# Graph layer and expert layer on one core: the zeros of a sums table issued in eight pieces from ScalarE's queue, and 14 instead of 11 steps of the neighbour loop fed by SyncE

## The chip, the cores and the metric

The kernel runs on one core of one Trainium2 chip. The metric is the device time of one execution in microseconds (us), lower is better. The engines are named as in the profile: PE (TensorE), DVE (VectorE), ACT (ScalarE), POOL (GpSimd) and SP (SyncE, which here only issues transfers). SPq, PEq and DVEq are the instruction queues of these engines.

## The reference

```python
x = x + gnn(layernorm(x), weight, gamma, beta, edge_weight, src, dst)     # x: 6250 x 256 float32
x = x + ffn(layernorm(x)[None], ...)[0]
# gnn: support = x @ hamilton(weight); out = segment_sum(edge_weight * support[src], dst)   (100000 edges, sorted by dst)
#      batch norm over the nodes, tanh
# ffn: h = x @ W_gat; an attention softmax over 131072 edges (unsorted) and self loops, summed by destination;
#      scores -> top 2 of 4 experts; out = sum of gate * (gelu(x @ W1 + b1) @ W2 + b2)
```

## The kernel before, in words

The program has five stages, and each engine has its instructions in a fixed order; they meet at semaphores.

1. **Start.** x is loaded and normalised, and stored to `x1_d` in DRAM.
2. **Neighbour loop**, 782 steps `k` of 128 edges each. For each step the 128 source rows (1 KB each) come from `x1_d`. For 771 steps (`BY_POOL`) POOL does it with one indirect transfer (L751) into one of 32 slots of `rows` (tile regC); PE waits for a group of eight at a time, and POOL starts a group of eight when the steps that used those slots are through: the first of index i waits for index i-25. For 11 steps (`BY_SP`: 96, 160, ... 736, every 64th) SP does it, row by row: eight times it loads 16 indices into registers (L593) and issues 16 transfers of one row (L596) into `spare`. There is one `spare` (part of tile grow), so SP starts the next batch only when PE has finished the step that used it (`s_step`, L593). PE multiplies each step's rows with a one-hot matrix (L1770, four passes a step), and DVE adds the result into the accumulator (L1311). Woven between the steps by number are a histogram of the second graph's keys (ACT L828, PE L1675), 49 tiles' products, 12 of the 13 column blocks `gnn_block` (PE L1707), and a bitonic sort of the 131072 keys on DVE (L1209), whose last operation falls at about step 727.
3. **Between the loops.** When the loop is through: the last block, batch norm, tanh, then for seven groups of seven node tiles the new x and the table row `tab` (DVE L1382 to L1401). POOL scatters `tab`'s rows to `adst_d` (L762, 49 transfers, each group after its `tab`), and then begins the next stage's gathers. Beside this SP stores the sorted keys to `srt_d` (L602), reads them back in 128 rows of another partitioning, `words` (L607), and DVE works on `words` from L1334 on: that instruction stands in DVE's order in the middle of the second group's tiles.
4. **Second graph and experts**: 784 gathers of POOL (L777), and the experts on PE and ACT beside them. Running sums go to the DRAM table `sums_d`, which must be zero where nothing is written.
5. **End**: sums fetched, gates, and the weighted sum of the experts' outputs.

The table `sums_d` (12288 KB) is zeroed by one transfer from the tile `zero`, which SP issues after the rows of step 736 and ahead of `srt_d` (L598). Two more transfers count on the same semaphore `s_adz`, and SP and POOL wait for all of it before stage 4's first stores and stage 3's scatters.

Of the kernel before, what the change touches and what calls it, by code (L numbers as in the profile page):

```python
# [22 lines left out]
P = 128  # L23
# [41 lines left out]
def gnn_moe(nc, x, src, dst, edge_weight, gnn_w, gnn_gamma, gnn_beta, w_gat, att_src, att_dst, b_gat,  # L65
            ln_gamma, ln_beta, w1, b1, w2, b2, edge_index, out):
    f32, bf16, i32, u32 = mybir.dt.float32, mybir.dt.bfloat16, mybir.dt.int32, mybir.dt.uint32
# [10 lines left out]
    GS = FULL + (REST > 0)  # L78
    ROWB = -(-GS // P)
# [11 lines left out]
    def columns(b):  # L91

        at = [WW * P * i for i in range(CB - 1)] + [NP - 2 * P, NP]
        return at[b], at[b + 1]

    def ready(b):

        return -(-(columns(b)[1] + SLACK) // SLOPE)

    BY_SP = [k for k in range(P // 2, GS) if k % (P // 2) == P // 4]  # L100
    BY_POOL = [k for k in range(GS) if k not in BY_SP]

    GP = len(BY_POOL)
# [11 lines left out]
    E2 = edge_index.shape[1]  # L115
    RUN = E2 // P
# [17 lines left out]
    W = HE + 2 * H  # L134
# [3 lines left out]
    def dram(name, shape, dt=f32):  # L138
        return nc.dram_tensor(name, shape, dt).ap()
# [6 lines left out]
    sums_d = dram("sums_d", [E2 + 1, W])  # L146
# [9 lines left out]
    def ops_up(i):  # L156

        return 4 * NSTART + 4 * LB * i + 2 * i * (i + 1)
# [7 lines left out]
    def step_up(i):  # L166

        return S0 + ops_up(i) + 2 * PAUSE * i - 1
# [5 lines left out]
    def buf_up(i):  # L174

        return (NSTART + sum(j + 2 for j in range(i))) % 2

    def buf_down(i):

        return (buf_up(i) + i + 1) % 2  # L180
# [5 lines left out]
    def step_hist(h):  # L186

        return HSTEP * (h + 1) + 4

    COUNTED = step_hist(HB - 1) + 8  # L190
    assert COUNTED + 8 < GS and step_up(PB) < GS

    ctx = ExitStack()
    with ctx:
        def sb(name, shape, dt=f32):
            return ctx.enter_context(nc.sbuf_tensor(name, shape, dt))

        def sem(name):
            return ctx.enter_context(nc.semaphore(name))
# [66 lines left out]
        esf, edf = [olf[:, D + i * ROWB * P:D + (i + 1) * ROWB * P].rearrange("p (c e) -> p c e", c=ROWB) for i in range(2)]  # L266
# [27 lines left out]
        zero = sb("zero", [P, ZC])  # L294
# [51 lines left out]
        growf = grow[:, :, :, :].rearrange("p a b c -> p (a b c)")  # L346
        eww = growf[:, KD * D:KD * D + ROWB * P].rearrange("p (c e) -> p c e", c=ROWB)
        FREE = KD * D + ROWB * P
# [4 lines left out]
        def row_indices(p):  # L353

            return growf[p:p + 1, FREE:FREE + ROWB * P].bitcast(u32)
# [93 lines left out]

        bank = [ctx.enter_context(nc.psum_tensor(f"bank{i}", [P, 512], f32)) for i in range(8)]  # L450

        def slot(s):

            return bank[s % SB][:, 0:KD * WN]
# [38 lines left out]
        s_zero, s_adz = sem("s_zero"), sem("s_adz")  # L493
# [34 lines left out]
        def every(ap, n):  # L528

            return ap.unsqueeze(1).to_broadcast([ap.shape[0], n, ap.shape[1]])  # L530
# [5 lines left out]
        def _(sp):  # L536
# [50 lines left out]
            at = [sp.alloc_register(f"row{i}") for i in range(HS)]  # L587
            for j, k in enumerate(BY_SP):
                if j:
                    sp.wait_ge(s_step, BY_SP[j - 1] + 1)  # L590
                c, p = k // P, k % P
                for e0 in range(0, P, HS):
                    sp.load(at, row_indices(p)[:, c * P + e0:c * P + e0 + HS])  # L593
                    for i in range(HS):
                        node = sp.snap(at[i], min_val=0, max_val=N - 1)
                        sp.dma_start(spare[e0 + i:e0 + i + 1, :], x1_d[bass.ds(node, 1), :]).then_inc(s_sprow, 16)  # L596

            sp.dma_start(sums_d[0:E2, :].rearrange("(p t) w -> p (t w)", p=P).rearrange("p (q z) -> p q z", z=P),  # L598
                         every(zero[:, 0:P], RUN * W // P)).then_inc(s_adz, 16)

            sp.wait_ge(s_so, SORTED)
            sp.dma_start(srt_d.rearrange("(p t) w -> p (t w)", p=P), srt[AT_SORTED][:, :]).then_inc(s_srtd, 16)  # L602
            sp.wait_ge(s_run, 1)
# [50 lines left out]
                             lc[:, hf, :, :]).then_inc(s_lcd[hf], 16)  # L654

            AHEAD = 4
            sp.wait_ge(s_adz, 16 * 3)
            for t in range(LAG, AHEAD):
                store_y(t)
                store_sums(t - LAG, (t - LAG) % 2)  # L660
# [56 lines left out]
        def _(pool):  # L717
# [36 lines left out]

            pool.wait_ge(s_gnn, 1)
            pool.iota(icol, pattern=[[1, RUN]], base=0, channel_multiplier=0).then_inc(s_icol, 1)
            pool.wait_ge(s_adz, 16 * 3)
            pool.wait_ge(s_seidx, 1)
            for n in range(NT):
                if n % LN == 0:  # L760
# [38 lines left out]
        def _(act):  # L799
# [23 lines left out]
            def histogram(h):  # L823

                act.wait_ge(s_hist, h + 1)
                for t in range(HT):
                    c = h * HT + t
                    act.activation(ol[:, h % 2, t, :], iof[:, :], ACT.Sign, bias=lof[:, c:c + 1], scale=1.0)  # L828
                    ins = act.activation(oh[:, h % 2, t, :], iohi[:, :], ACT.Sign, bias=hif[:, c:c + 1], scale=1.0)  # L829
                ins.then_inc(s_oh, 1)  # L830

            def signed(i):

                act.wait_ge(s_so, ops_up(i))
                act.activation(srt[1 - buf_up(i)][:, :], srt[buf_up(i)][:, :], ACT.Copy, scale=sgn[:, i:i + 1]).then_inc(s_sg, 1)

            def turned(crossing, to):

                act.wait_ge(s_xp, crossing + 1)
                for b in range(2):  # L840
                    act.activation(srt[to][:, b * 512:(b + 1) * 512], bank[5 + b][:, :], ACT.Copy).then_inc(s_xc, 1)

            def gnn_copy(b):

                c0, c1 = columns(b)
                act.wait_ge(s_bo, b + 1)
                for m in range(KD):
                    ins = act.activation(gnn[:, m, c0:c1], block_bank(b, m)[:, 0:c1 - c0], ACT.Copy)  # L848
                ins.then_inc(s_bc, 1)
# [6 lines left out]
            def sums_copy():  # L856

                act.wait_ge(s_cs, 1)
                act.activation(csum[:, :], bank[XC][:, 0:W], ACT.Copy).then_inc(s_cs, 1)

            def tile_copy(n):

                act.wait_ge(s_xt, n + 1)
                if n >= 2:
                    act.wait_ge(s_xw, n - 1)
                act.activation(xt[:, n % 2, :, :], bank[XT][:, 0:D].rearrange("p (k n) -> p k n", k=KD), ACT.Copy).then_inc(s_xtc, 1)

            def products_copy(g):

                act.wait_ge(s_xw, (g + 1) * LN)  # L870
                act.activation(tab[:, g * LN:(g + 1) * LN, :].rearrange("p n w -> p (n w)"), bank[XC][:, 0:LN * W], ACT.Copy).then_inc(s_xwc, 1)

            blocks = {ready(b) + ACT_BLOCK: b for b in woven}
            for k in range(GS):
                if k in blocks:
                    gnn_copy(blocks[k])
                if k == CSUM + 2:
                    sums_copy()
                if k - 2 in tiles:
                    tile_copy(tiles[k - 2])  # L880
                if k - XP - 2 in tiles and tiles[k - XP - 2] % LN == LN - 1:
                    products_copy(tiles[k - XP - 2] // LN)
                if k % HSTEP == 0 and k // HSTEP < HB:
                    histogram(k // HSTEP)
                if k in up:
                    signed(up[k])
                if k in up_turned:
                    turned(2 * up_turned[k], buf_up(up_turned[k]))
                if k in down_turned:
                    turned(2 * down_turned[k] + 1, 1 - buf_down(down_turned[k]))  # L890
# [156 lines left out]
        def _(dve):  # L1047
            v = Chain(dve, s_v)
# [26 lines left out]
            dve.wait_ge(s_edge, 16 * 9)  # L1075
            v.mark(dve.tensor_scalar(esf, esi, float(N - 1), 0.0, ALU.min, ALU.max))
            v(dve.tensor_copy(edf, edi))
            for p in sorted({k % P for k in BY_SP}):
                v.mark(dve.tensor_copy(row_indices(p), esf[p:p + 1, :, :].rearrange("p c e -> p (c e)")))
            v.wait()  # L1080
            v(dve.tensor_scalar(wv[:, :], pidf[:, :], float(SLOPE), float(-SLACK), ALU.mult, ALU.add))
            v(dve.tensor_tensor(wv[:, :], wv[:, :], edf[:, :, 0], ALU.max))
# [28 lines left out]
            for b in range(2):  # L1111
                dve.wait_ge(s_tr, 1)
                w = min(4 * P, ROWB * P - b * 4 * P)
# [17 lines left out]
            with dve.If(uns > 0):  # L1131
# [11 lines left out]
                with u.loop(0, GS, 1 + CB * 5) as k:  # L1143
                    dve.tensor_copy(idxr[:, 0, 0:1], step_src[:, bass.ds(k, 1)]).then_inc(s_uidx, 1)
                    u(dve.tensor_scalar(dcol[:, 1, :], dcol[:, 0, :], uabs[:, bass.ds(k, 1)], None, ALU.add))
                    for g in range(CB):
                        t = min(WW, NT - g * WW)
# [97 lines left out]
            def counted():  # L1245

                dve.wait_ge(s_hist, HB + 2)
                v(dve.tensor_copy(c50[:, :], bank[7][:, 0:NT + 1]))
                v(dve.tensor_tensor(half[:, :], c50[:, 1:NT + 1], c50[:, 0:NT], ALU.subtract))
                dve.tensor_scalar(half[:, :], half[:, :], 0.25, None, ALU.mult).then_inc(s_cnt, 1)  # L1250
# [54 lines left out]
            for k in range(GS):  # L1305
                if k % HS == 0:
                    dve.load(regs, wins[0:1, k:k + HS])
                w = dve.snap(regs[k % HS], min_val=0, max_val=WTOP)
# [6 lines left out]
                if k >= S0:  # L1315
                    next(sorter, None)
                if k == COUNTED:
                    counted()
                if k == COUNTED + 8:
                    segments()  # L1320
# [318 lines left out]
        def _(pe):  # L1639
# [31 lines left out]
            def histogram(h):  # L1671

                pe.wait_ge(s_oh, h + 1)
                for t in range(HT):
                    ins = pe.matmul(bank[7][:, 0:NT + 1], ol[:, h % 2, t, :], oh[:, h % 2, t, :], start=False, stop=False, skip_group_check=True)  # L1675
                ins.then_inc(s_hist, 1)
# [61 lines left out]
            for k in range(GS):  # L1738
# [12 lines left out]
                if (k - 4) % HSTEP == 0 and 0 < (k - 4) // HSTEP <= HB:  # L1751
                    histogram((k - 4) // HSTEP - 1)
                if k == COUNTED + 3:
                    counts()
                if k in blocks:
                    pe.wait_ge(s_acc, ready(blocks[k]) + SB)
                    gnn_block(blocks[k])
                if k in BY_SP:
                    pe.wait_ge(s_sprow, 16 * P * (BY_SP.index(k) + 1))
                    given = spare  # L1760
# [131 lines left out]
```

## Time and profile before

| | |
|---|---|
| time, median of 3 runs | 2296.04 us (2293.29 to 2296.51) |
| the profiled execution | 2291.44 us; its span 2289.6 us |
| neighbour loop, first indirect transfer to last step | 52.8 to 1053.3 us |
| busy in the span | POOL 70%, PE 81%, ACT 46%, DVE 45% |
| DMA traffic from 983 to 1036 us | 350 GB/s, against 106 GB/s from 918 to 983 us |

Times in the rows are microseconds from the span's start. The profile prints, for each group of instructions, how long the engine stood idle before it and what ended that wait. Most of the chain that ended last is POOL's own instructions, one after another, so a microsecond counts if it lies ahead of POOL's last long series or inside it.

### The profile page before, as it was taken

Reading aid. Unit: us, or ns where it says so; the run is one execution under the profiler, and the core shown is the slowest. Engines: PE = TensorE matmul, PEld = TensorE weight load, DVE = VectorE, ACT = ScalarE, POOL = GpSimd, SP = SyncE. Lnnn points to the kernel's source line nnn. Section 1 sums busy time; section 2 is a strip of 40 time slices with the busy share of each in tenths; the row PEclk is TensorE's granted clock in tenths of the full one; section 3 lists DMA queues with packets and bytes.
Section 4 is the critical chain, followed back from the end, with each engine's and each line's share of the span. In section 5 each row is a group of like instructions: output and inputs, shape, how many; then the busy total and the mean of one; then the engine's idle time right before and its main releaser. Section 6 shows DMA issues by size and latency. Waiting matters only on the chain.

```text
span 2289.6 us, 37208 instructions
## 1 busy us (share of the span) xinstructions
PE 1850.5 (81%) x8979; PEld 1549.7 (68%) x8979; DVE 1030.8 (45%) x3863; ACT 1049.2 (46%) x3308; POOL 1611.2 (70%) x1672
## 2 busy tenths in 40 slices
PE   1588888887888778777899999999998999981048
PEld 0578878777887777766757777777776666761037
DVE  7667665566565665664800223222313122131347
ACT  6765666767667666304162333333333223320036
POOL 1777777777777777773577777777777777777470
PEclk7555555655656555555579999999999998996569
DMA  8933333333333333391612122122122212124486
GB/s 271 253 106 104 105 105 107 104 105 104 104 104 106 103 105 105 107 313 60 199 45 47 35 60 60 35 60 60 35 60 48 48 35 60 35 61 137 170 260 211
DMA packets 171835, 242.40 MB, mean 106 GB/s; under 512 B 43562, under 2 KB 128697, under 8 KB 171524
## 3 DMA queue, kind: packets, MB, share of 16 engines
q0 software_dynamic: 65328, 111.54, 20.7%
q1 hardware_dynamic: 106324, 128.96, 16.8%
q14 instruction: 134, 1.10, 0.2%
q8 instruction: 49, 0.80, 0.1%
HBM read 166.83 MB, written 73.54 MB: 105 GB/s over the span
## 4 chain that ended last, share of the span: by engine, by line
POOL 59%; issue 20%; PE 9%; DMA 4%; DVE 3%; ACT 3%; SPq 2%; POOLq 0%; DVEq 0%; ACTq 0%
POOL grow L777 33%; POOL regC L751 24%; PE bank L1770 4%; PE bank L1865 2%; POOL adst_d L762 2%; DMA srt_d<-srt 2%; SPq L607 2%; DMA regC<-x_d,regE 1%; ACT regA L811 1%; PE bank L1707 1%; ACT ol L828 1%; PE bank L1681 1%; PE bank L1863 1%; ACT ohf L829 0%; POOL grow L794 0%
## 5 line engine op out<-in xcount | busy, mean ns | idle before, releaser
L751 POOL DMA_INDIRECT regC<-x_d,regE x771 | 757.8, 983 | 284.3 <-issue 229.8
L777 POOL DMA_INDIRECT grow<-node_d,srt x784 | 751.2, 958 | 238.9 <-issue 238.6
L1770 PE MATMUL bank<-regC 128*128 128x64 f32 x3084 | 652.1, 392 | 168.8 <-DMA regC<-x_d,regE 146.3
L1770 PEld LDWEIGHTS bank<-regC 128*128 128x128 f32 x3084 | 621.8, 303 | 191.9 <-DMA regC<-x_d,regE 163.2
L828 ACT ACTIVATE ol<-iof,sint 128x128 bf16<-128x128 f32 x1024 | 400.2, 391 | 50.1 <-PE bank L1675 43.2
L1817 PE MATMUL bank<-regB,regC 128*128 (+2 forms) x1600 | 385.1, 393 | 34.2 <-ACT ol L942 33.7
L1311 DVE TENSOR_TENSOR regB<-regB,bank 128x128 f32 x782 | 224.7, 287 | 373.6 <-PE bank L1770 351.9
L942 ACT ACTIVATE ol<-bank,b1s 128x256 f32<-128x256 f32 (+1 forms) x400 | 176.5, 475 | 469.8 <-PE bank L1828 461.7
L1827 PE MATMUL bank<-regC,ol 128*128 128x256 f32 x1568 | 386.1, 390 | 0.5 <-ACT ol L942 0.5
L1817 PEld LDWEIGHTS bank<-regB,regC 128*128 128x128 f32 x1600 | 298.5, 195 | 113.0 <-ACT ol L942 42.7
L1827 PEld LDWEIGHTS bank<-regC,ol 128*128 128x128 f32 x1568 | 293.4, 193 | 71.2 <-issue 31.9
L829 ACT ACTIVATE ohf<-iohi,kint 128x50 bf16<-128x50 f32 x1024 | 333.6, 326 | 0.0
L1209 DVE TENSOR_TENSOR srt<-srt 128x256 f32<-128x256 f32 x612 | 257.2, 420 | 0.0
L1161 DVE TENSOR_SCALAR regC<-iof,regE 128x64 f32<-128x64 f32 x782 | 253.1, 325 | 4.6 <-issue 4.2
L1455 DVE COPY regA<-grow 128x384 f32<-128x384 f32 x50 | 32.0, 640 | 405.8 <-DMA grow<-node_d,srt 402.5
L1469 DVE TENSOR_TENSOR ohf<-regA,ol 128x512 f32<-128x512 f32 x25 | 17.4, 696 | 316.4 <-ACT ol L971 316.4
L1828 PE MATMUL bank<-regC,ones 1*128 1x256 f32 x392 | 136.0, 426 | 0.0
L1828 PEld LDWEIGHTS bank<-regC,ones 1*128 1x128 f32 x392 | 57.3, 182 | 65.1 <-issue 65.1
L848 ACT ACTIVATE regB<-bank 128x512 f32<-128x512 f32 (+2 forms) x26 | 13.5, 570 | 163.3 <-PE bank L1707 163.3
L762 POOL DMA_INDIRECT adst_d<-tab,sidx x49 | 48.4, 988 | 51.6 <-DVE tab L1401 37.2
L1852 PE MATMUL bank<-ident,cin 128*20 128x128 f32 x4 | 1.0, 412 | 93.1 <-DVEq L1505 93.1
L970 ACT ACTIVATE ol<-ol 128x128 f32<-128x128 f32 x32 | 9.9, 309 | 142.0 <-DVEq L1466 130.7
(343 smaller groups left out, 1606.5 us busy)
## 6 DMA issues: line engine op xcount, KB each, us to landing
y_d<-regA SPq DMA_DIRECT2D x49, 512.0 KB, 3.4
grow<-x_d SPq DMA_DIRECT2D x1408, 1.0 KB
x_d<-regA SPq DMA_DIRECT2D x14, 896.0 KB, 4.1
grow<-node_d,srt POOLq DMA_INDIRECT x784, 2.4
regC<-x_d,regE POOLq DMA_INDIRECT x771, 3.6
sums_d<-zero SPq DMA_DIRECT2D x1, 12288.0 KB
sums_d<-regA SPq DMA_DIRECT2D x32, 384.0 KB, 3.5
regB<-y_d SPq DMA_DIRECT2D x24, 512.0 KB, 4.1
```

What stands on the lines that cost most here:

```text
L751: pool.indirect_dma_start(rows[:, i % RS, :], None, x1_d, bass.IndirectOffsetOnAxis(ap=step_src[:, k:k + 1], axis=0)).then_inc(landing(i)[ ...
L777: pool.indirect_dma_start(gslot(h)[:, t, :], None, node_d, bass.IndirectOffsetOnAxis(ap=srcu[:, h * HT + t:h * HT + t + 1], axis=0)).then_ ...
L828: act.activation(ol[:, h % 2, t, :], iof[:, :], ACT.Sign, bias=lof[:, c:c + 1], scale=1.0)
L829: ins = act.activation(oh[:, h % 2, t, :], iohi[:, :], ACT.Sign, bias=hif[:, c:c + 1], scale=1.0)
L942: act.activation(hh[:, m, 0:T], bank[m][:, 0:T], ACT.Gelu, bias=b1s[:, e, m:m + 1], scale=1.0).then_inc(s_hh, 1)
L1161: return dve.tensor_scalar(onehot[:, k % OS, :], iof[:, 0:WN], stcol[:, 1, k:k + 1], stcol[:, 2, k:k + 1], ALU.is_equal, ALU.mult).then_in ...
L1209: dve.tensor_tensor(out[at], x[at], y[at], op).then_inc(s_so, 1)
L1311: dve.tensor_tensor(acc[:, :, bass.ds(w, WN)], acc[:, :, bass.ds(w, WN)], slot(k).rearrange("p (k n) -> p k n", k=KD), ALU.add).then_inc(s ...
L1770: ins = pe.matmul(slot(k)[:, m * WN:(m + 1) * WN], given[:, m * P:(m + 1) * P], onehot[:, k % OS, :], start=True, stop=True)
L1817: ins = pe.matmul(bank[m][:, 0:T], w1s[:, e, k, m * P:(m + 1) * P], x3T[:, k, bass.ds(i * TB, T)], start=k == 0, stop=k == KD - 1)
L1827: pe.matmul(bank[4 + a][:, 0:D], hh[:, k, a * P:(a + 1) * P], w2s[:, e, k, :], start=k == 0, stop=False)
L1828: ins = pe.matmul(bank[4 + a][:, 0:D], ones[0:1, 0:P], b2s[0:1, e, :], start=False, stop=True)
```

## The change

It has three parts. (1) `BY_SP` becomes 60, 112, ... 736: 14 steps, every 52nd, and POOL keeps 768. (2) The zeros are no longer issued by SP at L598; ACT issues an eighth of them (1536 KB) at each of the steps 100, 170, ... 590. (3) DVE's copy of the row indices for SP covers all 128 partitions in one instruction, where two instructions copied one partition each.

```diff
-    BY_SP = [k for k in range(P // 2, GS) if k % (P // 2) == P // 4]
+    BY_SP = list(range(60, 740, 52))
     BY_POOL = [k for k in range(GS) if k not in BY_SP]
...
+        PIECES = 8
+        zero_steps = {100 + 70 * i: i for i in range(PIECES)}
...
-            sp.dma_start(sums_d[0:E2, :].rearrange("(p t) w -> p (t w)", p=P).rearrange("p (q z) -> p q z", z=P),
-                         every(zero[:, 0:P], RUN * W // P)).then_inc(s_adz, 16)
-
             sp.wait_ge(s_so, SORTED)
...
-            sp.wait_ge(s_adz, 16 * 3)
+            sp.wait_ge(s_adz, 16 * (2 + PIECES))
...
-            pool.wait_ge(s_adz, 16 * 3)
+            pool.wait_ge(s_adz, 16 * (2 + PIECES))
...
+            def zero_sums(i):
+
+                q = RUN * W // P // PIECES
+                act.dma_start(sums_d[0:E2, :].rearrange("(p t) w -> p (t w)", p=P).rearrange("p (q z) -> p q z", z=P)[:, i * q:(i + 1) * q, :],
+                              every(zero[:, 0:P], q)).then_inc(s_adz, 16)
+
             for k in range(GS):
+                if k in zero_steps:
+                    zero_sums(zero_steps[k])
...
-            for p in sorted({k % P for k in BY_SP}):
-                v.mark(dve.tensor_copy(row_indices(p), esf[p:p + 1, :, :].rearrange("p c e -> p (c e)")))
+            v.mark(dve.tensor_copy(growf[:, FREE:FREE + ROWB * P].bitcast(u32), esf.rearrange("p c e -> p (c e)")))
```

On SP, this is the end of the batch for step 736 and what follows it, before:

```order
L595 ISA
L596 DMA grow<-x_d 1x256
L598 DMA sums_d<-zero 24576x1x128
L602 DMA srt_d<-srt 128x1024
L605 TENSOR_LOAD runi
L605 ISA x2
L607 DMA srt<-srt_d 1x1024
```

and the same place after the change:

```order
L599 ISA
L600 DMA grow<-x_d 1x256
L603 DMA srt_d<-srt 128x1024
L606 TENSOR_LOAD runi
L606 ISA x2
L608 DMA srt<-srt_d 1x1024
```

The store of the sorted keys now follows the last row directly. On PE, this is the place where the loop first uses `spare` after the change (the rows that read tile grow as `regC,grow`); before, the same stretch of the loop, steps 49 to 70, takes POOL's rows only:

```order
L1770 MATMUL bank<-regC 128x64 x22
L1675 MATMUL bank<-ohf,ol 128x50 x16
L1770 MATMUL bank<-regC 128x64 x22
L1675 MATMUL bank<-ohf,ol 128x50 x16
L1770 MATMUL bank<-regC 128x64 x16
L1707 MATMUL bank<-regB,grow 128x512 x4
```

After:

```order
L1778 MATMUL bank<-regC 128x64 x22
L1683 MATMUL bank<-ohf,ol 128x50 x16
L1778 MATMUL bank<-regC 128x64 x2
L1778 MATMUL bank<-regC,grow 128x64 x2
L1778 MATMUL bank<-regC 128x64 x18
L1683 MATMUL bank<-ohf,ol 128x50 x16
L1778 MATMUL bank<-regC 128x64 x16
L1715 MATMUL bank<-regB,grow 128x512 x4
```

Step 60 now stands one step behind a histogram and reads the rows that SP has loaded; SP's batch for it is its first.

## Rows read from the trace of the kernel before

**Rows 1.** The page: chain that ended last, by engine.

```profile
POOL 59%; issue 20%; PE 9%; DMA 4%; DVE 3%; ACT 3%; SPq 2%; POOLq 0%; DVEq 0%; ACTq 0%
```

**Rows 2.** The page's costliest groups: busy us, mean ns | idle before, releaser.

```profile
L751 POOL DMA_INDIRECT regC<-x_d,regE x771 | 757.8, 983 | 284.3 <-issue 229.8
```

**Rows 3.** Timeline of POOL, 1044 to 1101 us: start, duration, instruction [idle before].

```profile
1044.32 0.95 POOL L751 DMA_INDIRECT regC<-x_d,regE  x1 [0.31 <-issue]
...
1077.54 1.04 POOL L762 DMA_INDIRECT adst_d<-tab,sidx  x1 [22.68 <-DVE tab L1401]
...
1085.26 0.97 POOL L762 DMA_INDIRECT adst_d<-tab,sidx  x1 [0.30 <-issue]
1100.80 0.97 POOL L762 DMA_INDIRECT adst_d<-tab,sidx  x1 [14.57 <-DVE tab L1401]
```

**Rows 4.** Timeline of DVE, 1090 to 1101 us.

```profile
1090.60 0.69 DVE L1334 TENSOR_SCALAR kint<-srt 128x1024 int32<-128x1024 int32 x1 [12.22 <-DMA srt<-srt_d]
...
1100.19 0.33 DVE L1401 TENSOR_TENSOR tab<-tab,rs 128x168 f32<-128x168 f32 x1
```

**Rows 5.** Timeline of SP: two of its 11 batches, and after the last.

```profile
95.78 65.29 SPq L596 DMA_DIRECT2D grow<-x_d  x128
...
271.88 63.09 SPq L596 DMA_DIRECT2D grow<-x_d  x128
...
982.76 0.58 SPq L598 DMA_DIRECT2D sums_d<-zero  x1
996.89 32.86 SPq L602 DMA_DIRECT2D srt_d<-srt  x1
1036.38 53.08 SPq L607 DMA_DIRECT2D srt<-srt_d  x128
```

**Rows 6.** Pieces of the chain in order of time: start, us, what.

```profile
737.86 2.36 PE bank L1770 x20
...
996.89 38.59 DMA srt_d<-srt
...
1089.23 1.34 DMA srt<-srt_d
```

**Rows 7.** Waits of SP: us in total, times, longest us.

```profile
SPq L593 <- PE bank L1770: 181.2, 10, 28.0
```

**Rows 8.** SP's index load at 270.6 us: duration ns min/median/max, first and last start.

```profile
L593 SPq TENSOR_LOAD <-grow x1: 1130/1130/1130, 270.6 to 270.6; - x1
```

**Rows 9.** Timeline of PE: steps 59 to 63, step 160, and step 736 to 781.

```profile
140.81 4.51 PE L1770 MATMUL bank<-regC 128*128 128x64 f32 x20
...
269.49 1.06 PE L1770 MATMUL bank<-regC,grow 128*128 128x64 f32 x4
...
1003.31 1.06 PE L1770 MATMUL bank<-regC,grow 128*128 128x64 f32 x4
...
1009.30 7.06 PE L1770 MATMUL bank<-regC 128*128 128x64 f32 x32 [3.22 <-DVE regB L1311]
1017.65 7.09 PE L1770 MATMUL bank<-regC 128*128 128x64 f32 x32 [1.29 <-DMA regC<-x_d,regE]
1026.34 7.09 PE L1770 MATMUL bank<-regC 128*128 128x64 f32 x32 [1.60 <-DMA regC<-x_d,regE]
1035.71 2.82 PE L1770 MATMUL bank<-regC 128*128 128x64 f32 x12 [2.29 <-DMA regC<-x_d,regE]
...
1045.22 8.12 PE L1770 MATMUL bank<-regC 128*128 128x64 f32 x44 [0.82 <-DVE regB L1311]
```

**Rows 10.** DVE's three register loads between 983 and 1035 us: ns min/median/max.

```profile
L1307 DVEq TENSOR_LOAD <-grow x3: 1100/1364/4871, 982.8 to 1022.4; - x3
```

**Rows 11.** The page: transfers by issue, KB each, median us from issue to landing.

```profile
y_d<-regA SPq DMA_DIRECT2D x49, 512.0 KB, 3.4
...
regC<-x_d,regE POOLq DMA_INDIRECT x771, 3.6
```

**Rows 12.** DVE's copies of row indices at the start.

```profile
L1079 DVE CAST grow<-ol x2: 617/620/623, 10.3 to 10.9; 1x896 uint32<-1x896 f32 x2
```

**Rows 13.** Busy time by stretch of PE, PEld, DVE, ACT, POOL; PEclk, DMA share, GB/s.

```profile
190.00:271.00 81.00, 71.33 (x404) 66.75 (x403) 54.05 (x194) 53.00 (x201) 61.76 (x64) 0.54 0.37 105
...
983.00:1036.00 53.00, 36.27 (x171) 35.02 (x170) 32.03 (x133) 0.00 (x0) 40.29 (x42) 0.53 1.07 350
```

More of the change, by code:

```diff
@@ L190, in gnn_moe @@
     COUNTED = step_hist(HB - 1) + 8
+    assert all(k % P for k in BY_SP)
     assert COUNTED + 8 < GS and step_up(PB) < GS
```

## The prediction

> **What bounds the kernel now.** I read the chain first: POOL and the gaps between its instructions hold 79% of it [rows 1]. So the question is what comes ahead of POOL's last series and what POOL waits for. Two places matter.
>
> The first is the neighbour loop. POOL issues 771 indirect transfers there, 983 ns of work and 0.30 us between two [rows 2, 3]. From 52.8 to 1044.3 us that is 1.29 us for each. SP's 11 steps are hidden: SP waits 181.2 us in 10 waits for PE to release `spare` [rows 7], 18.1 us a batch. A batch begins with an index load at 270.6, its first transfer starts at 271.88 and its last ends 63.09 us later [rows 5, 8]: 64.4 us in a period of 64 steps, about 81.5 us.
>
> The second is between the loops. POOL waits until 1077.54 for the first group of `tab`, does seven scatters, and then stands idle for 14.57 us because the second group's `tab` (L1401, 1100.19) is late [rows 3, 4]. It is late because DVE stood 12.22 us at L1334, waiting for `words` [rows 4]. And these were late because the store of the sorted keys, issued at 996.89, took 38.59 us: it sits on SP's queue behind the zeros issued at 982.76, and only at 1036.38 could SP begin the 128 reads, 53.08 us of issuing [rows 5, 6].
>
> **The change part by part.**
>
> *The zeros leave SP's queue.* Without them the store of 512 KB should land in some 3.4 us, as the other stores of that size do [rows 11]. That removes a stall of 12.2 us on DVE. POOL's gap does not close by more: the second `tab` would be ready at 1100.5 - 12.2 = 1088.3, POOL is through with the first seven at 1086.2. Gain **12.2 us**, if `words` arrive in time in the new schedule (below).
>
> *Three more steps on SP.* By POOL's pace alone this gives 3 x 1.29 = 3.9 us. But the period of SP's steps falls from 64 to 52, and 51 x 1.29 = 65.8 us is all POOL takes for it. What does a cycle of SP cost when nothing waits for POOL? Index load to first transfer 1.3; 128 transfers 63.1; landing of the last: the last 4 KB read of the keys let DVE start 1.34 us after its issue began, so 1.2 after it ended [rows 5, 6]; then PE's four passes of 1.06 us, after which SP begins (step 160: passes 269.49 to 270.55, index load 270.6) [rows 8, 9], 1.2 with the wake. The sum is 1.3 + 63.1 + 1.2 + 1.2 = **66.8 us**. That is above 65.8, so SP cannot catch up with POOL; once behind, it sets the pace. Only the landing is unsure: from 1.3 us after issue to the 3.6 us of the gathers of 128 rows [rows 6, 11], which would make a cycle up to 2.3 us longer. I take the near end, since one row is like one row of keys.
>
> And it is behind from its first step. SP's first batch ends at 95.78 + 65.29 = 161.1 [rows 5]; nothing in the change moves its start. Before, PE was at steps 59 to 63 at 140.81 to 145.3 [rows 9], so at step 60, where `spare` is now first needed, PE waits some 20 us. Step 60 is released at 161.1 + 1.2 + 1.2 = 163.5, and step 736, 13 cycles on, at 163.5 + 13 x 66.8 = 1031.9. Before, step 736 was through at 1003.31 + 1.06 = 1004.4 [rows 9]. So **27.5 us later**. POOL, up to 25 steps ahead, stands and waits for slots meanwhile; its 3.9 us are worth nothing. PE can keep this pace: 71.3 us of work in 64 steps [rows 13] is 58 in 52.
>
> *The tail of the loop*, steps 737 to 781, took from 1004.4 to 1045.22 + 8.12 = 1053.3, 49.0 us. In it were 3.22 us of waiting for DVE, whose register load took 4.87 us in place of 1.1, and 1.29 + 1.60 + 2.29 of waiting for rows [rows 9, 10], all of it while the zeros kept the transfers at 350 GB/s [rows 13]. With the zeros gone and POOL far ahead: 49.0 - 8.4 = **40.6 us**. Loop's end: 1031.9 + 40.6 = 1072.5, **19.2 us later** than before.
>
> *The zeros' new place.* Eight pieces of 52.7/8 = 6.6 us each [rows 5, 6] fall on the loop while SP sets its pace. What they can hurt on the path is SP's batch. Below: nothing. Above, by the nearest row: of DVE's loads in the zeros' window two came after their start and took 1364 and 4871 ns against 1100 [rows 10], a mean of 2.0 us more; SP has a load every 8 us, so 0.8 in each piece, 8 x 0.8 x 2.0 = 13 us. I take the middle, **6 us**, since only one load of the two was long. ACT's eight issues of some 0.6 us [rows 5] lie in an engine that works 53 us of 81 [rows 13], and cost nothing; were that cover gone, 5 us.
>
> Here the Trainium skill bears on it ("DMA: Bandwidth & Descriptors", section "Issuing engines are not separate DMA queues"): transfers of SP, ACT and POOL share the same 16 DMA engines and interleave. The trace agrees so far: under the zeros POOL's rows came, with PE waiting 1.3 to 2.3 us, while the keys, in the zeros' own queue, took 38.6 us. By that page alone the row transfers would pass the pieces and this term would be near 0.
>
> *DVE's copy*: one instruction in place of two of 0.62 us [rows 12], at 10 us, well before SP's first load; nothing.
>
> *Do the words come in time?* SP's last row is issued 2.4 us ahead of 1031.9 + 6, at 1035.5; the sort's last operation (step 727) lies before it, since PE must have passed step 735. Store 3.4 and reads 53.1, landing 1.2: about 1093. DVE asks for them 12.22 us before 1090.60, which is 25.1 us after the loop's end [rows 4, 9], now 1078.5 + 25.1 = 1103.6. Ten us to spare, so the 12.2 stand.
>
> *Sum*: +27.5 - 8.4 + 6 - 12.2 = **+12.9 us**. Everything after is POOL's series, which moves as a whole. On the profiled execution's 2291.44 that is 2304.3; the median of the runs is 4.6 us above it, so **2309 us**.
>
> The same page (section "Anatomy of one DMA") puts about 2.0 us of fixed cost on a transfer, measured on POOL's path. The row above says 1.3 for SP's. By the page, the cycle would be 0.7 longer and the result some 9 us later; I keep the row.
>
> **The rivals.**
>
> *A. SP keeps pace, and the change gains.* The whole rests on a cycle of 66.8 against a break-even that is near: with the sum above and the zeros' term at 0, the change is neutral at 66.3 a cycle and 4.6 us faster below 65.9. If SP's transfers went 1% quicker (they are paced by nothing but their own issue), this is reached. Were SP never late, the gain would be 3.9 + 12.2 + up to 8.4 = 24 us, 2272. Against it: all batches but the first took within a microsecond of 64.4, and step 60 is late whatever the cycle. Some 2285 to 2291; chance 0.12.
>
> *B. A quick tail.* PE's clock stands mostly at its lower level in the loop (granted 0.53 to 0.54 [rows 13]), 0.85 us a step. Where it was full, 20 passes took 2.36 us [rows 6], 0.47 a step. Were the tail run so after PE's waits, it would be some 17 us shorter. Then the words bind: issued from 1029.5 on, they land near 1087, 4 us earlier than before, and the end moves by -4 to +2 (the 6 us of the zeros' term). 2292 to 2299; chance 0.13, together with the case of a cycle near break-even, which ends in the same place.
>
> *C. Pieces hold SP up for their whole length.* If rows issued behind a piece stand as the keys did, each costs up to 6.6 us: 53 in all in place of 6, 2356. Half of that, 2332. For it: the store's issue blocked SP for 32.86 us [rows 5]; against it, that was one queue. Chance 0.15.
>
> *D. The landing is slow*, 3.6 us: 13 x 2.3 = 30 us more, 2339. Chance 0.05.
>
> **How the numbers follow.** The forecast has 0.55, A 0.12, B 0.13, C 0.15, D 0.05. A measurement of this kernel tells 0.2%, 4.6 us, from no change. Slower by more: most of the forecast, C and D, 0.73; within: B's upper half and the forecast's lower edge, 0.15; faster: 0.12. The range: down to 2293 leaves out A, up to 2334 leaves out the far half of C and D: about 0.8.
>
> **What would show it.** Right: PE's row of step 60 stands after a wait of some 20 us and ends near 163; SP's wait at its first load of a batch falls from 18.1 us to about 2.4 (landing and PE's passes), 13 times; step 736 near 1032 to 1045; POOL shows waits for PE's steps; the last step near 1072 to 1085; the DVE row of L1334 has no wait, and POOL's second scatter group starts within 3 us of its first. Wrong: SP's waits stay long, or PE shows no waits for grow<-x_d. SP's batches above 64.4 us where a piece runs would speak for C.

## The result and the profile after

| | before | after |
|---|---|---|
| median | 2296.28 us (4 runs) | 2311.72 us (2309.77 to 2313.25, 4 runs) |
| profiled execution, time | 2291.44 us | 2309.77 us |
| its span | 2289.6 us | 2308.0 us |

The ratio of the times is 1.0068, 95% interval 1.0051 to 1.0086: slower by 15 us, against the 13 us that the prediction expected.

The chain by engine is the first thing to look at:

```profile
POOL 35%; SPq 29%; issue 21%; PE 8%; DVE 2%; ACT 2%; DMA 1%; POOLq 0%; DVEq 0%; ACTq 0%
```

SPq, 2% before [rows 1], now holds 29%: the neighbour loop hangs on SP's issuing. What POOL lost shows in the transfers of L752 (what they waited for, us, times); the waits for PE are waits for a free slot:

```profile
L752 POOL DMA_INDIRECT regC<-x_d,regE x768: 940/946/1587, 52.1 to 1063.3; - x192
...
  issue: 226.3, 742
...
  PE bank L1778: 29.1, 25
```

POOL's last row transfer starts at 1063.3, 19 us later than before [rows 3], though it has three fewer. The waits of SP and of PE (us in total, times, longest):

```profile
SPq L597 <- PE bank L1778: 41.2, 13, 4.2
```

```profile
PE bank L1778 <- DMA grow<-x_d: 142.6, 13, 18.6
```

SP's wait for PE was 181.2 in 10 [rows 7]. What is left is 3.2 each by this count, and 2.5 on average from the end of a batch's last transfer to the next index load: landing and PE's four passes. PE's waits for SP's rows did not exist before. Their sum is not the loss, though: PE's waits for POOL's rows fell from 146.3 us in 64 to 37.4 in 5, because POOL runs ahead while PE waits for SP. In PE's timeline the waits for SP's rows stand at the steps that read `spare` (start, duration, instruction, idle before), and the tail follows the last of them:

```profile
160.26 1.11 PE L1778 MATMUL bank<-regC,grow 128*128 128x64 f32 x4 [18.58 <-DMA grow<-x_d]
...
1038.54 1.11 PE L1778 MATMUL bank<-regC,grow 128*128 128x64 f32 x4 [6.61 <-DMA grow<-x_d]
1039.45 24.95 PE L1778 MATMUL bank<-regC 128*128 128x64 f32 x116
1064.19 3.94 PE L1715 MATMUL bank<-regB,grow 128*128 128x384 f32 x8
...
1071.38 8.16 PE L1778 MATMUL bank<-regC 128*128 128x64 f32 x44 [0.82 <-DVE regB L1319]
```

Step 60 waits 18.58 us, step 736 is through at 1039.65, and the loop ends at 1079.5. The tail, 39.9 us, has none of the waits of [rows 9] but the 0.82. Then SP's queue, with the batch of step 528, which meets a piece of zeros, and the last batch, which meets none, the store of the keys and their reads:

```profile
705.90 64.02 SPq L600 DMA_DIRECT2D grow<-x_d  x128
```

```profile
974.74 62.26 SPq L600 DMA_DIRECT2D grow<-x_d  x128
1037.05 0.38 SPq L603 DMA_DIRECT2D srt_d<-srt  x1
```

```profile
1041.20 53.07 SPq L608 DMA_DIRECT2D srt<-srt_d  x128
```

The store lands in 3.3 us, where it took 38.59 [rows 6]; the first read is issued 4.1 us after it. On DVE and POOL the stall between the loops is gone:

```profile
1104.43 0.80 DVE L1342 TENSOR_SCALAR kint<-srt 128x1024 int32<-128x1024 int32 x1
```

```profile
1103.68 1.05 POOL L763 DMA_INDIRECT adst_d<-tab,sidx  x1 [22.62 <-DVE tab L1409]
...
1106.38 1.60 POOL L763 DMA_INDIRECT adst_d<-tab,sidx  x1 [0.30 <-issue]
1108.28 2.55 POOL L763 DMA_INDIRECT adst_d<-tab,sidx  x1 [0.30 <-issue]
...
1114.94 0.96 POOL L763 DMA_INDIRECT adst_d<-tab,sidx  x1 [0.30 <-issue]
...
1169.08 0.98 POOL L768 DMA_INDIRECT arow<-node_d,key0u  x1 [0.30 <-issue]
```

DVE's instruction has no wait, against 12.22 us [rows 4], and POOL's gap of 14.57 us [rows 3] does not come again: the second group's first scatter (1114.94) follows at once. Of these 14.3 us two slower scatters, 1.60 and 2.55 us where the others take 0.97, take 2.2 back. POOL's first scatter is 26.1 us later than before (1077.54), its fetch `arow` only 13.9 us (it was at 1155.16). From there to the end of the span another 4.4 us were added. They lie behind everything that was changed, and their cause is open; the runs of this kernel differ by 3.5 us.

What a piece of zeros does to SP is seen in the chain at 391 us, where ACT's third piece begins: start, us, what. SP's transfers take 0.22 us to issue, and then four of them take longer:

```profile
391.27 0.22 SPq L600
...
391.68 0.33 SPq L600
...
392.21 0.96 SPq L600
...
393.36 0.96 SPq L600
...
394.51 0.72 SPq L600
...
395.43 0.22 SPq L600
```

That is 0.11 + 0.74 + 0.74 + 0.50 = 2.1 us for this piece. The batch of 64.02 is 1.8 longer than that of 62.26; over batches 2 to 14, the eight that a piece meets take 64.58 on average and the five others 62.39, so a piece costs 2.2 us and the eight cost 17.6. ACT's own issue is short (duration ns min/median/max):

```profile
L877 ACTq DMA_DIRECT2D sums_d<-zero x8: 378/379/434, 202.8 to 823.7; - x8
```

### The profile page after: what moved, and what is told of

Same layout as the page of the kernel before. It is cut to its first block, busy times and chain, and to the rows that moved or that the text cites. A ratio compares the mean times of both kernels' runs of the same rounds, so it can differ in the third digit from the quotient of the medians.

```text
span 2308.0 us, 38387 instructions
## 1 busy us (share of the span) xinstructions
PE 1851.3 (80%) x8979; PEld 1561.2 (68%) x8979; DVE 1029.4 (45%) x3862; ACT 1048.0 (45%) x3308; POOL 1612.8 (70%) x1669
## 3 DMA queue, kind: packets, MB, share of 16 engines
q0 software_dynamic: 65184, 111.14, 20.1%
## 4 chain that ended last, share of the span: by engine, by line
POOL 35%; SPq 29%; issue 21%; PE 8%; DVE 2%; ACT 2%; DMA 1%; POOLq 0%; DVEq 0%; ACTq 0%
POOL grow L778 32%; SPq L600 19%; SPq L597 5%; PE bank L1778 4%; SPq L599 3%; POOL adst_d L763 2%; PE bank L1873 2%; SPq L587 1%; ACT regA L812 1%; DMA grow<-x_d 1%; PE bank L1871 1%; PE bank L1715 1%; POOL grow L795 0%; SPq L581 0%; PE bank L1809 0%
## 5 line engine op out<-in xcount | busy, mean ns | idle before, releaser
L752 POOL DMA_INDIRECT regC<-x_d,regE x768 | 756.7, 985 | 304.4 <-issue 226.3
L1778 PE MATMUL bank<-regC 128*128 128x64 f32 x3072 | 647.1, 395 | 58.9 <-DMA regC<-x_d,regE 37.4
L1778 PE MATMUL bank<-regC,grow 128*128 128x64 f32 x56 | 15.5, 432 | 142.6 <-DMA grow<-x_d 142.6
L1778 PEld LDWEIGHTS bank<-regC,grow 128*128 128x128 f32 x56 | 13.0, 323 | 145.0 <-DMA grow<-x_d 145.0
```

The costliest lines, as they stand in the source:

```text
L752: pool.indirect_dma_start(rows[:, i % RS, :], None, x1_d, bass.IndirectOffsetOnAxis(ap=step_src[:, k:k + 1], axis=0)).then_inc(landing(i)[ ...
L1778: ins = pe.matmul(slot(k)[:, m * WN:(m + 1) * WN], given[:, m * P:(m + 1) * P], onehot[:, k % OS, :], start=True, stop=True)
```

## The experiments

Theory 1 is the prediction's: SP's cycle (its batch, the landing, PE's step) sets the loop's pace in the changed kernel. The rivals are that the pieces of zeros alone cost, or that something else of the 14 steps does. All medians below stand beside the kernel before on the same chip: 2293.77 us for the first four kernels, 2294.24 us for the last four.

**The zeros alone.** The changed kernel with the steps as before.

```diff
-    BY_SP = list(range(60, 740, 52))
+    BY_SP = [k for k in range(P // 2, GS) if k % (P // 2) == P // 4]
```

> The zeros in eight pieces on ScalarE's queue, but SyncE's steps as before (11, every 64th). Theory 1 (SyncE's cycle sets the loop's pace in the changed kernel, the zeros' move by itself gains): SyncE waits 18 us a batch here, which covers the some 2 us that a piece adds; the 12.2 us stall on the sorted keys goes, and the loop's tail loses some 4 us of contention, so about 2280 us. Theory 2 (the pieces in the loop are what costs, by making PE wait for rows): 2297 us or more.

2281.16 us, ratio 0.9942 (0.9928 to 0.9956). SP's wait for PE (us, times, longest) and one of its batches that meets a piece:

```profile
SPq L597 <- PE bank L1778: 173.2, 10, 30.6
```

```profile
515.79 64.46 SPq L600 DMA_DIRECT2D grow<-x_d  x128
```

The pieces are paid here too, 2.2 us a batch, out of SP's waiting of 17 us a batch, so they cost nothing, and PE has no wait for SP's rows. In this batch it is mostly a register load that the piece at 545.9 lengthens, 2.75 us in place of some 1.2 (duration ns min/median/max of its eight loads):

```profile
L597 SPq TENSOR_LOAD <-grow x8: 1133/1226/2752, 514.5 to 572.1; - x8
```

This is as theory 1 has it; the zeros' move by itself makes the kernel 0.6% faster.

**The steps alone.** The kernel before with the new `BY_SP` and DVE's single copy; the zeros stay on SP.

```diff
-    BY_SP = [k for k in range(P // 2, GS) if k % (P // 2) == P // 4]
+    BY_SP = list(range(60, 740, 52))
```

> The 14 steps, every 52nd, but the zeros in one transfer on SyncE's queue as before. Theory 1: without pieces SyncE's batches are 63.7 us and its cycle 66.2, so step 736 is through near 1024; the zeros then stand ahead of the sorted keys, which land some 53 us later, and the words near 1130, 40 us later than before the change: about 2335 us. Theory 2 (the steps gain 3.9 us by themselves, the pieces cost): about 2292 us.

2341.05 us, ratio 1.0202 (1.0187 to 1.0216). Step 736 on PE, SP after its last batch, and DVE where it needs the words:

```profile
1033.26 1.12 PE L1769 MATMUL bank<-regC,grow 128*128 128x64 f32 x4 [8.22 <-DMA grow<-x_d]
```

```profile
1032.29 0.59 SPq L598 DMA_DIRECT2D sums_d<-zero  x1
1032.93 42.43 SPq L602 DMA_DIRECT2D srt_d<-srt  x1
1080.51 53.07 SPq L607 DMA_DIRECT2D srt<-srt_d  x128
```

```profile
1134.85 0.69 DVE L1333 TENSOR_SCALAR kint<-srt 128x1024 int32<-128x1024 int32 x1 [31.98 <-DMA srt<-srt_d]
```

The late last batch pushes the zeros and with them the keys: DVE's instruction comes 44.3 us later than before. This is as theory 1 has it, though the last batch was to be over near 1022 and is over at 1032.2: with their index load the batches here take 64.4 to 64.9 us, as in the kernel before, not the 63.7 of the changed one. The row of PE shows more. With no piece at all, step 736 is 30 us later than before (1003.31), against 35 us in the changed kernel, and SP's cycle is (1033.26 - 161.47)/13 = 67.1 us against 67.6. So the 14 steps by themselves put SP behind, and what the zeros' move added to the loop is some 5 us net: the pieces cost 17.6, and the issues of SP's rows, shorter by some 0.9 us a batch in the changed kernel, give most of it back.

**The pieces twice.**

```diff
+    pad_d = dram("pad_d", [E2, W])
...
+        pad_steps = {135 + 70 * i: i for i in range(PIECES)}
...
+                if k in pad_steps:
+                    zero_sums(pad_steps[k], pad_d)
```

> The changed kernel, with eight more pieces of zeros of the same size, to a table that nobody reads, halfway between the others. Theory 1 with the batches as the changed kernel's trace shows them (each piece adds some 2.2 us to SyncE's batch): 17 us more, 2329 us. With the prediction's term (6 us for eight pieces): 2318 us. If pieces cost nothing and something else lengthened the batches: 2312 us.

2330.42 us, ratio 1.0158 (1.0144 to 1.0172). Step 736 and a batch (528) that meets two pieces:

```profile
1058.65 1.12 PE L1782 MATMUL bank<-regC,grow 128*128 128x64 f32 x4 [6.30 <-DMA grow<-x_d]
```

```profile
717.82 67.79 SPq L602 DMA_DIRECT2D grow<-x_d  x128
```

Step 736 comes 20.1 us later than in the changed kernel for eight pieces more, 2.5 us each. As the price of eight pieces the prediction's 6 us are refuted; the 17 to 20 us of the traces hold.

**Two tiles for SP's rows.**

```diff
-        spare = growf[:, FREE + ROWB * P:FREE + ROWB * P + D]
+        spare = [growf[:, FREE + ROWB * P + i * D:FREE + ROWB * P + (i + 1) * D] for i in range(2)]
...
-                if j:
-                    sp.wait_ge(s_step, BY_SP[j - 1] + 1)
+                if j >= 2:
+                    sp.wait_ge(s_step, BY_SP[j - 2] + 1)
...
-                    pe.wait_ge(s_sprow, 16 * P * (BY_SP.index(k) + 1))
-                    given = spare
+                    j = BY_SP.index(k)
+                    pe.wait_ge(s_sprow[j % 2], 16 * P * (j // 2 + 1))
+                    given = spare[j % 2]
```

> The changed kernel with two tiles for SyncE's rows, in turn, so that SyncE starts the next batch without waiting for the landing and PE's step. Theory 1: the cycle falls by the 2.5 us of landing and PE's passes to SyncE's own issuing, 63.7 us and 66 with a piece, mean 65.0, below POOL's 65.8; step 60 still waits some 19 us, but PE makes it good, and the loop ends near 1050: 2280 us. Rival (the issuing itself is what is too slow, or the 19 us at step 60 stay to the end): 2300 us or more.

2283.22 us, ratio 0.9951 (0.9937 to 0.9965): 11 us faster than the kernel before, where the changed kernel was 15 us slower, with the same steps and the same pieces. SP's waits all but vanish, and the last step that uses its rows comes 29 us earlier:

```profile
SPq L597 <- PE bank L1779: 1.2, 2, 0.9
```

```profile
1009.55 1.12 PE L1779 MATMUL bank<-regC,grow 128*128 128x64 f32 x4 [3.31 <-DMA grow<-x_d]
```

A cycle is now (1009.55 - 160.55)/13 = 65.3 us, just under POOL's 65.8. So without the some 2.5 us between a batch's end and the next one's start, 13 times, SP keeps POOL's pace. That each transfer is slow to issue is not enough for a loss. PE still waits for SP's rows at 13 steps, 117.4 us in all against 142.6 in the changed kernel, so SP is still what comes last there; but it no longer falls further behind. What counts is when step 736 is through, and not the sum of these waits.

**Two tiles, and a start at step 80.** In the kernel of two tiles:

```diff
-    BY_SP = list(range(60, 740, 52))
+    BY_SP = list(range(80, 740, 52))
```

> The changed kernel with two tiles for SyncE's rows and the steps 80, 132, ... 704 (13, every 52nd), so that neither the first batch nor the cycle is late. Theory 1: POOL sets the loop's pace as in the run with the zeros alone, with two steps fewer for it, 2.6 us: about 2279 us. If two spares still leave SyncE on the path: 2283 us or more, as in the run before with two spares.

2280.84 us, ratio 0.9943 (0.9931 to 0.9955). PE never stands over 0.13 us before a step with SP's rows; the waits of SP sum to:

```profile
SPq L597 <- PE bank L1779: 8.0, 11, 1.2
```

It is not told apart from the zeros alone (2281.16): the two steps more that SP has are worth 2.6 us by POOL's pace, within what separates single runs. Against the two tiles from step 60 it also shows how little the late first batch costs when the cycle is short enough: 2 to 3 us, hardly more than the scatter of the runs.

**One tile, every 54th step from 76** (13 steps).

```diff
-    BY_SP = list(range(60, 740, 52))
+    BY_SP = list(range(76, 740, 54))
```

> The changed kernel with one tile for SyncE's rows, but the steps 76, 130, ... 724 (13, every 54th). Theory 1: POOL needs 53 x 1.29 = 68.4 us for a period, SyncE's cycle is 66.2 and with a piece 68.4, so it is just not late: 2279 to 2284 us, 30 us less than the changed kernel for two steps of period and 16 of start. Rival (more than 11 steps by SyncE with one tile cost whatever their spacing): 2300 us or more.

2284.52 us, ratio 0.9954 (0.9940 to 0.9969), half a microsecond above the expected 2279 to 2284. Two steps more of period, 16 of start and one batch less turn a loss of 15 us into a gain of 10, with one tile. It stands at the edge: PE waits 30.6 us in 7 waits for SP's rows. Which of the three differences does it is shown by the next kernel, which has 13 steps too and starts 4 steps later, but keeps the period.

**One tile, every 52nd step from 80** (13 steps).

```diff
-    BY_SP = list(range(60, 740, 52))
+    BY_SP = list(range(80, 740, 52))
```

> The changed kernel with one tile and the steps 80, 132, ... 704 (13, every 52nd): the period is kept, the 19 us of waiting at the first step go. Theory 1: SyncE's cycle of 67.5 still loses 1.7 us a period to POOL, some 20 us by step 704, of which PE wins a part back in the 77 steps that are left: about 2289 us. If the late first step were all of the loss: 2279 us; if the cycle were all of it: 2311 us.

2303.29 us (2294.98 to 2308.73), ratio 1.0048 (1.0031 to 1.0064). A miss in size: it lies between the two extremes, as theory 1 has it, but 14 us above its number. In the profiled execution, the fastest (2294.98), the first and last steps with SP's rows are:

```profile
169.97 0.61 PE L1778 MATMUL bank<-regC,grow 128*128 128x64 f32 x4
```

```profile
985.66 1.11 PE L1778 MATMUL bank<-regC,grow 128*128 128x64 f32 x4 [15.53 <-DMA grow<-x_d]
```

No wait at the first; (985.66 - 169.97)/12 = 68.0 us a cycle. The cycle loses 2 us a period to POOL, and before the last step PE waits 15.5. With one tile and 13 steps, a period of 54 takes 2284.52 us and one of 52 takes 2303.29: the period is the matter, not the number of steps. Of the changed kernel's loss the cycle is the larger share: with one tile and no late start the kernel is still 9 us slower than before, and with two tiles (the kernel above from step 80) it is 13 us faster. Why the other three runs are 8 to 14 us slower than the profiled one is open.

**The zeros in one piece** at step 100.

```diff
-        PIECES = 8
+        PIECES = 1
```

> The changed kernel with all zeros in one transfer from ScalarE's queue at step 100. In the trace, SyncE's transfers take 0.9 in place of 0.22 us to issue while ScalarE's piece begins, three or four of them a piece, 2.2 us in all. Theory 1 (what is paid is the generation of the piece's descriptors, which goes with the bytes): one batch grows by some 18 us, the sum stays: 2311 us. Rival (paid once for each transfer): 15 us less, 2296 us.

2319.54 us (2309.32 to 2329.68), ratio 1.0125 (1.0104 to 1.0147). The batch beside the zeros, its register loads (ns, as above), and a later batch:

```profile
161.82 76.91 SPq L600 DMA_DIRECT2D grow<-x_d  x128
```

```profile
L597 SPq TENSOR_LOAD <-grow x8: 1160/1255/5262, 160.5 to 229.7; - x8
```

```profile
311.61 62.44 SPq L600 DMA_DIRECT2D grow<-x_d  x128
```

One batch grows by 14.5 us and the later ones take 62.4 on average. Of the 14.5, some 9 are in eleven of SP's issues, and 5 in two register loads of 5.26 and 2.15 us in place of some 1.2. PE's step begins 4.5 us after this batch's last issue started, 3 us later than with the other batches. Together that is 17.5 us, as for the eight pieces (17.6), and step 736 starts at 1037.01 against 1038.54. So the cost goes with the bytes, not with the number of transfers, and the rival falls. The profiled execution took 2309.32, as the changed kernel did; the 8 us that the median lies above 2311 are not explained, and these runs spread by 20 us.

## Why the prediction was right

The range and the direction held, and so did the main mechanism, SP's cycle; one term of the sum was mis-sized, and its mechanism seen only in part, and another error hid it.

- *SP's cycle of 66.8 us.* Measured over 13 cycles: (1038.54 - 160.26)/13 = 67.6, pieces included. By its parts, as means: the batches without a piece took 62.4 us where 63.1 was taken from the kernel before [rows 5], 0.7 x 13 = 9 us less in all; PE's step began 1.4 us after the end of the last issue, where 1.2 was taken for the landing, 2 us more in all.
- *The late start.* PE was to wait some 20 us at step 60: 18.58. Released near 163.5 was forecast, 161.4 measured.
- *Step 736* at 1031.9 + 6 = 1037.9: 1039.65.
- *The tail*, 40.6 us: 39.9. The waits under the zeros went, as forecast.
- *The zeros' pieces*, 6 us: this term was mis-sized. The trace has 2.2 us a piece, 17.6 us in all, and the doubled pieces 2.5 us each, 20 us; both lie above even the 13 us that I took as the upper bound. The mechanism I gave was only a part of it: I priced register loads alone. In the changed kernel's profile none of SP's loads grew (at most 1.47 us), and what grew was the issue of its transfers, at the start of each piece; DVE's load at 392.2 took 3.65 us. In the profiles of the seven other kernels with the zeros on ACT's queue, two to four of SP's loads did grow, to between 1.7 and 5.3 us. The rival C, pieces holding SP up for their whole 6.6 us, had a third of its price. The rule that transfers issued by different engines run on the same DMA engines and interleave (the Trainium skill, "DMA: Bandwidth & Descriptors", section "Issuing engines are not separate DMA queues") agrees with the data here: POOL's rows came through under the zeros [rows 9]. The issue on SP is what was held up, and the term is not near 0.
- *The words*: asked for at 1103.6 by the forecast, 1104.43 in the trace, without a wait. The store landed in 3.3 us, as forecast (3.4). The stall of 12.2 us went, and POOL's `arow` is 26.1 - 12.2 = 13.9 us later, against a forecast sum of 12.9. The 4.4 us that came behind it stood in no term.
- *POOL's three saved transfers* were worth nothing, as said: it waits 29.1 us in 25 waits for slots.
- *One of the signs* was set down wrongly, if the start of the first scatter group is meant: the second could not start within 3 us of it, since seven scatters alone took 8.7 us before [rows 3]. It started 11.3 us after it, and 0.30 us after the first group's end.
- Rival A (SP keeps pace) is refuted for this kernel, and shown to be near: the kernels with two tiles or a period of 54 are such cases, 2281 to 2285 us. The 1% by which SP's transfers had to be quicker for it did come, 62.4 us a batch for 63.1, and the price of the pieces took it away. I gave it a gain of 24 us at the most; 13 us was the most that any kernel reached. Rival B did not occur: PE's steps in the tail took 24.95 us for 29 steps, 0.86 each, at a granted clock of 0.50 (1.2 GHz). The slow landing of rival D did not occur either: PE's step began 1.2 to 1.8 us after the last issue's start wherever it waited for the rows.

So the result is near the centre in part by luck: batches shorter by 9 us in all and pieces dearer by some 12 us nearly cancel. The 6 us are near the net 5 us by which the steps alone and the changed kernel differ at step 736, but not for the reason given.

## What to carry to other kernels

A queue that refills one buffer has a cycle of issue, landing and the consumer's step; give it work only at a period longer than that sum, and count when the first batch is ready. Its slack is also what pays for other transfers issued meanwhile, so the worth of one change depends on the other: the zeros' move gained 13 us with the steps every 64, and with it in place the steps every 52 made a gain of 13 us a loss of 15. If the period must be short, a second buffer takes landing and consumer out of the cycle.

## What the runs showed that I had not expected

When ACT issued a piece of 1536 KB in 512 B rows, what SP had under way took longer: three or four of its single-row issues, mostly 0.7 to 1.2 us each in place of 0.22, or a register load, up to 4.5 us in place of some 1.2, with fewer of the issues. On average it was 2.2 to 2.5 us a piece; for all 12288 KB at once it was 14.5 us of one batch and 3 us of landing. A register load of DVE took 4.87 us while the zeros ran at 350 GB/s [rows 10, 13].

In every kernel with the zeros on ACT's queue, SP's row transfers took less to issue than in the kernels with the zeros on its own. Here are 20 of the changed kernel and 22 of the kernel before (ns min/median/max):

```profile
L600 SPq DMA_DIRECT2D grow<-x_d x20: 217/218/253, 209.8 to 218.9; - x20
```

```profile
L596 SPq DMA_DIRECT2D grow<-x_d x22: 224/225/259, 639.8 to 649.9; - x22
```

At 7 ns each that is 0.9 us of a batch. Its cause is open: SP's 128 reads of the keys took 224 ns each in the changed kernel too, so it does not hold for every transfer of SP there.
